# Down projection of an expert layer: odd tiles accumulate in the gate projection's PSUM tiles

**Profile.** How to read it: one execution, slowest core, us unless ns; L and a number is a source line. 1 busy time by engine, 2 the same in 40 slices (tenths; PEclk the granted TensorE clock), 3 DMA queues, 4 the chain that set the end, 5 groups by cost and what they waited for, 6 DMA issues and landing times. The chain is left out here.

```text
span 4367.6 us, 49506 instructions; the slowest of 8 cores (4351.2 to 4367.6 us)
## 1 busy us (share of the span) xinstructions
PE 3229.4 (74%) x14195; PEld 1295.9 (30%) x14408; DVE 1193.8 (27%) x3454; ACT 949.9 (22%) x1948; POOL 173.4 (4%) x202
## 2 busy tenths in 40 slices
PE   3444433456867884999847989798988979899896
PEld 1222222112212121211123434343443434344342
DVE  3444455234232114111141111211221122122216
ACT  0000000333634661666501101010110101011010
POOL 0000000000000000000011001010000101000000
PEclk8777756555555555555558999999999999999999
DMA  4110022100000000000036334041433304143101
GB/s 71 34 34 29 29 82 63 32 8 15 1 13 10 1 1 22 1 1 1 1 46 73 29 41 39 12 54 15 51 30 41 38 12 56 15 51 30 27 1 78
DMA packets 217583, 129.89 MB, mean 30 GB/s; under 512 B 191200, under 2 KB 191200, under 8 KB 217328
## 3 DMA queue, kind: packets, MB, share of 16 engines
q0 software_dynamic: 203504, 76.36, 15.4%
q1 hardware_dynamic: 13824, 50.34, 3.6%
HBM read 192.51 MB, written 8.39 MB: 46 GB/s over the span
## 5 line engine op out<-in xcount | busy, mean ns | idle before, releaser
L809 PE MATMUL pD<-wd_sb,ht 128*128 128x512 bf16 x2760 | 624.6, 379 | 200.6 <-DVEq L827 189.4
L488 PE MATMUL pAV<-PT,Vs 128*65 128x512 bf16 (+3 forms) x1280 | 624.5, 563 | 105.2 <-DVEq L539 55.0
L467 ACT ACTIVATE PT<-pS 128x512 bf16<-128x512 f32 (+3 forms) x1280 | 612.8, 530 | 384.7 <-PE pS L457 372.5
L780 PE MATMUL pG<-xfT,wg_sb 128*128 128x512 bf16 x2759 | 661.3, 380 | 25.3 <-DMA wg_sb<-w_gate 22.4
L790 PE MATMUL pU<-xfT,wu_sb 128*128 128x512 bf16 x2760 | 660.6, 379 | 3.0
L796 ACT ACTIVATE sG<-pG 128x512 bf16<-128x512 f32 x352 | 210.1, 597 | 1723.6 <-PE pG L780 1723.6
L799 DVE TENSOR_TENSOR ht<-sG,pU 128x512 bf16<-128x512 bf16 x352 | 242.1, 688 | 993.8 <-PE pU L790 993.8
L809 PEld LDWEIGHTS pD<-wd_sb,ht 128*128 128x128 bf16 x2816 | 266.2, 97 | 559.1 <-issue 256.5
L780 PEld LDWEIGHTS pG<-xfT,wg_sb 128*128 128x128 bf16 x2816 | 275.7, 98 | 355.3 <-issue 23.9
L790 PEld LDWEIGHTS pU<-xfT,wu_sb 128*128 128x128 bf16 x2816 | 275.8, 98 | 333.0 <-issue 1.4
L457 PE MATMUL pS<-LQT,JLKT 6*128 6x512 bf16 (+3 forms) x1280 | 357.9, 537 | 4.5 <-ACT PT L467 2.2
(11 more groups left out here) (113 smaller groups left out, 1415.3 us busy)
## 6 DMA issues: line engine op xcount, KB each, us to landing
wg_sb<-w_gate POOLq DMA_DIRECT2D x88, 256.0 KB, 4.4
wu_sb<-w_up POOLq DMA_DIRECT2D x88, 256.0 KB, 5.3
wd_sb<-w_down POOLq DMA_DIRECT2D x8, 2816.0 KB, 19.7
xa<-x_kv SPq DMA_DIRECT2D x32, 512.0 KB, 3.6
xa<-xq SPq DMA_DIRECT2D x16, 512.0 KB, 3.4
xa<-xq_prev SPq DMA_DIRECT2D x16, 512.0 KB, 3.5
xqr<-xq SPq DMA_DIRECT2D x16, 512.0 KB, 3.5
out_q<-outst SPq DMA_DIRECT2D x16, 512.0 KB, 2.6
```

Of the source, the lines that this page charges most:

```text
L467: P.emit("scalar", lambda s, sb=sb, off=off, pslot=pslot, ncols=ncols: s.activation(PT[pslot][:, 0:ncols], pS[sb][:, off:512], AF.Exp, bia ...
L488: return te.matmul(pAV[hb][:, off:512], Vs[:, kc, h, :], PT[pslot][:, 0:ncols], start=(kc == 0), stop=(kc == K - 1))
L780: ins = te.matmul(pG[gi][:], wg_sb[:, hc * 8 + dc, :], xfT[:, dc, tc * 512:(tc + 1) * 512], start=(dc == 0), stop=(dc == 7))
L809: ins = te.matmul(pD[:, nb * 512:(nb + 1) * 512], ht_sb[:, hc, t * 128:(t + 1) * 128], wd_sb[:, hc, nb * 512:(nb + 1) * 512], start=(hc == ...
```

**Old kernel.**

| | before |
|---|---|
| median of 3 executions | 4478.72 us (4368.36 to 4595.93) |
| the profiled execution's own time | 4369.25 us |
| span of the profile (slowest core) | 4367.6 us |
| spans of the 8 cores | 4351.2 to 4367.6 us |
| TensorE matmuls busy | 3229.4 us (74%) |
| VectorE busy | 1193.8 us (27%) |
| ScalarE busy | 949.9 us (22%) |
| down matmuls (L809) | 624.6 us busy, 200.6 us idle before them |
| gate and up matmuls (L780, L790) | 661.3 and 660.6 us busy, 25.3 and 3.0 us idle before them |

**Task.**

```python
x = layernorm(x + attention(x, W1_q, W2_q, W1_k, W2_k, W_v, b_v, W_o, b_o))   # 16 heads, causal
x = layernorm(x + moe(x, w_router, w_gate, w_up, w_down))

def moe(x, ...):                       # T tokens, D = 1024, E = 8 experts, H = 1408
    comb = ...                         # (T, E): top-2 router weights, zero for the others
    g = jnp.einsum('td,edh->eth', xf, w_gate)
    u = jnp.einsum('td,edh->eth', xf, w_up)
    h = jax.nn.silu(g) * u
    out_e = jnp.einsum('eth,ehd->etd', h, w_down)
    return jnp.einsum('etd,te->td', out_e, comb)
```

**Modification.** Odd token tiles of the down projection are accumulated in pG0 (columns 0 to 511) and pG1 (columns 512 to 1023), even tiles in pD as before. A down round waits for the addition of the round before the last. VectorE adds an odd tile in two halves; in the last expert the two row sums are joined by a drain and a small add. The first gate round of each expert but the first waits for all additions of the expert before.

```diff
+            st3 = sbD("st3", [128, 1], F32)
...
-                        P.emit("tensor", gmm,
-                               waits=[("wg", 16 * NHC * (e + 1)), ("xft", XFT_ALL),
-                                      ("sg", P.val("sg") - 1)], inc="gmm")
+                        gwaits = [("wg", 16 * NHC * (e + 1)), ("xft", XFT_ALL),
+                                  ("sg", P.val("sg") - 1)]
+                        if e and hc == 0 and tc == 0:
+                            gwaits.append(("acc", 16 * e))
+                        P.emit("tensor", gmm, waits=gwaits, inc="gmm")
...
+                    odd = t % 2 == 1
+                    if odd:
+                        def dmm(te, t=t):
+                            ins = None
+                            for hc in range(NHC):
+                                ins = te.matmul(pG0[:], ht_sb[:, hc, t * 128:(t + 1) * 128],
+                                                wd_sb[:, hc, 0:512],
                                                 start=(hc == 0), stop=(hc == NHC - 1))
+                                ins = te.matmul(pG1[:], ht_sb[:, hc, t * 128:(t + 1) * 128],
+                                                wd_sb[:, hc, 512:1024],
+                                                start=(hc == 0), stop=(hc == NHC - 1))
+                            return ins
+                    else:
...
                     P.emit("tensor", dmm,
-                           waits=[("wd", 16 * (e + 1)), ("hm", HM_E), ("acc", P.val("acc"))],
+                           waits=[("wd", 16 * (e + 1)), ("hm", HM_E),
+                                  ("acc", max(0, P.val("acc") - 1))],
                            inc="dmm")
-                    if e == NE - 1:
+                    if odd:
+                        if e == NE - 1:
+                            P.emit("vector", lambda v, e=e, t=t: v.scalar_tensor_tensor(
+                                acc_t[:, t, 0:512], pG0[:], comb_t[:, t, e:e + 1], acc_t[:, t, 0:512],
+                                ALU.mult, ALU.add, accum_out=st2[:, 0:1]),
+                                waits=[("dmm", P.val("dmm"))])
+                            P.emit("vector", lambda v, e=e, t=t: v.scalar_tensor_tensor(
+                                acc_t[:, t, 512:1024], pG1[:], comb_t[:, t, e:e + 1], acc_t[:, t, 512:1024],
+                                ALU.mult, ALU.add, accum_out=st3[:, 0:1]))
+                            P.emit("vector", lambda v: v.drain())
+                            P.emit("vector", lambda v: v.tensor_add(st2[:, 0:1], st2[:, 0:1], st3[:, 0:1]))
+                        else:
...
+                    elif e == NE - 1:
```

More of the change, by code:

```diff
@@ L804, in build_program @@
                 for t in range(NSLOT):
[L805 to L811, removed]
-                                                start=(hc == 0), stop=(hc == NHC - 1))
-                        return ins
+                    odd = t % 2 == 1
@@ new lines, in build_program, with dmm @@
+                    if odd:
[4 more added lines that the diff above has]
+                                                wd_sb[:, hc, 0:512],
+                                                start=(hc == 0), stop=(hc == NHC - 1))
+                                ins = te.matmul(pG1[:], ht_sb[:, hc, t * 128:(t + 1) * 128],
[3 more added lines that the diff above has]
+                    else:
+                        def dmm(te, t=t):
+                            ins = None
+                            for hc in range(NHC):
+                                for nb in range(2):
+                                    ins = te.matmul(pD[:, nb * 512:(nb + 1) * 512],
+                                                    ht_sb[:, hc, t * 128:(t + 1) * 128],
+                                                    wd_sb[:, hc, nb * 512:(nb + 1) * 512],
+                                                    start=(hc == 0), stop=(hc == NHC - 1))
+                            return ins
@@ L814, in build_program @@
                     P.emit("tensor", dmm,
-                           waits=[("wd", 16 * (e + 1)), ("hm", HM_E), ("acc", P.val("acc"))],
+                           waits=[("wd", 16 * (e + 1)), ("hm", HM_E),
+                                  ("acc", max(0, P.val("acc") - 1))],
                            inc="dmm")
-                    if e == NE - 1:
+                    if odd:
[10 more added lines that the diff above has]
+                        else:
+                            P.emit("vector", lambda v, e=e, t=t: v.scalar_tensor_tensor(
+                                acc_t[:, t, 0:512], pG0[:], comb_t[:, t, e:e + 1], acc_t[:, t, 0:512],
+                                ALU.mult, ALU.add),
+                                waits=[("dmm", P.val("dmm"))])
+                            P.emit("vector", lambda v, e=e, t=t: v.scalar_tensor_tensor(
+                                acc_t[:, t, 512:1024], pG1[:], comb_t[:, t, e:e + 1], acc_t[:, t, 512:1024],
+                                ALU.mult, ALU.add))
+                    elif e == NE - 1:
```

**Estimate beforehand.** TensorE was taken to set the expert stage's pace up to the last expert, where VectorE takes over. Terms 183 - 12 + 12 = 183 us off the profiled 4369 us led to a prediction of 4187 us, range 4168 to 4320 us.

**After the run.** The edit saved 4.0% of the run time.

| | before | changed |
|---|---|---|
| executions timed | 10 | 10 |
| median | 4368.78 us | 4193.03 us |
| all executions | 4367.42 to 4739.23 us | 4189.51 to 4560.34 us |
| ratio to before, 95% interval | | 0.9596 [0.9584, 0.9609] |

In 4 of the 10 timed executions of either kernel the cores of one die or of both were granted a lower TensorE clock and took longer; the comparisons, here and in the experiments, leave such executions out, the profiled one of the changed kernel (4269.36 us) is so affected on die 0 and is read on die 1 (cores 4 to 7), and the median of 3 in the front of this document, 4478.72 us, held two of them. The time fell by 4.0%, some 176 us.

What follows compares the result with a forecast made beforehand.

Steps and rivals of the forecast that it cites:

- All three terms of the sum: Expert stage: 183 us from shorter down rounds, minus 12 us for a new gate wait, plus 12 us in the last expert.
- the shorter rounds of seven experts: Down projection: a round takes 4.74 us instead of 6.48, gaining 1.74 us; 15 rounds of seven experts give 183 us.
- the new wait: Next expert's first gate matmul waits for the last odd addition, seven times about 1.7 us: minus 12 us.
- the last expert: VectorE becomes the limit there; mean 5.7 us a tile instead of 6.48, gaining 0.8 us over 15 rounds, 12 us.
- the risk named: Expert stage: near-pauseless TensorE granted mean clock 0.9 instead of 1.00, costing about 200 us, giving 4,390 us; slower: chance 0.02.

**Why the prediction was right, and what of it was off.**

The forecast was 4187 us, a gain of 183 us (4.2%) from 4369 us, which makes 4186 us; the changed kernel took 4193.03 us at the median, a ratio of 0.9596 [0.9584, 0.9609], a gain of about 176 us. The direction and the mechanism held. All three terms of the sum came out a little worse than forecast, by the trace of core 5: the shorter rounds of seven experts by under 1 us, the new wait by 1 us, the last expert by 5 us. No error hid another.

**The main cause: TensorE no longer waits for the addition of the tile just finished.** Before, each of the 128 down rounds filled the one pD, and 120 of them waited for VectorE, 189.4 us in all. With a second accumulator these waits are gone but for 12 in the last expert, 11.3 us in all. Putting only the wait back, with the second accumulator and the split additions kept, gave 4392.74 and 4394.40 us: the whole gain is lost, and 26 to 28 us more, against the 4366.48 us of the kernel before in the same series. So neither the other banks nor the two half additions bring any time; they only make it possible to drop the wait.

**The round: right.** The forecast took 22 matmuls at the 0.216 us of an unbroken stretch, so 4.74 us for a round in place of 6.48 us. The trace after has 4.75 us, 1.73 us less than before. Reading the gain from start to start was what mattered: the 1.56 us of idle time shown before a round would have given 164 us for the 105 rounds of seven experts (15 in each), not 183 us, since matmuls also overlap at their ends when no gap parts them.

**The new wait at an expert's start: right in kind, sized 1 us low.** The next expert's first gate matmul has to wait until the last odd tile has been added; forecast was seven times 1.7 us, 12 us. The trace has seven waits, 11.8 us in all, plus 0.17 us of lost overlap each, 13 us together. With even and odd tiles swapped, so that the gate's tiles are free one round earlier, the stretch that holds seven experts became 12.7 us shorter, 1755.8 in place of 1768.5 us, and the kernel took 4178.40 us, a gain of 188 us on the 4366.48 us of the kernel before in the same series. Seven experts so gained 169.2 us by the trace of one core, where 171 was forecast (183 - 12).

**The last expert: the limit was right, the gain mis-sized.** The forecast said that VectorE's chain, which there holds a tile's addition and layer norm, would take over at a mean of 5.7 us a tile and give 12 us back. It did take over, at 5.81 us (5.62 even, 6.01 odd), and 7.0 us came back: from the last gate matmul to the end it took 107.3 us, before 114.3. That is 7.0 us in place of 12, and three things make the 5 us:

- The pace, 0.11 us a tile slower than estimated, took 15 x 0.11 = 1.7 us. Of the 1.04 us that VectorE had idled for TensorE, a gap of 0.19 us stays ahead of each addition, so an even tile takes 6.48 - 1.04 + 0.19 = 5.63 us (5.62 measured) and not 5.4. An odd one costs 0.39 us more, where 0.5 was estimated.
- Multiplying the pace by 15 left out the slower first tiles (6.83 and 6.36 us between the first three additions). From the first addition to the last it was 89.2 us where 15 x 5.81 is 87.2; before it was 97.6 us, where 15 x 6.48 is 97.2. That makes 1.6 us.
- The last addition starts 9.8 us before the span's end, where it was 8.5 us before the change: 1.3 us. Of these 0.4 us are the split addition of the last tile, which is now an odd one (5.06 against 4.68 us to the start of VectorE's last instruction, the scaling of the output). The other 0.9 us lie behind that start (4.71 against 3.77 us) and are not the split's: with the tiles swapped, so that the last one is again added in one piece, it is 4.78 us, and with the last expert kept as before 3.87 us. What takes them the traces do not show.

That VectorE's chain is the limit was shown by leaving the layer norm out: the tiles then came every 4.75 us, and the stretch from the last gate matmul to the end fell from 107.3 to 86.2 us. With the last expert kept as in the kernel before it was 115.1 us, and the kernel took 4196.24 and 4197.13 us.

**The clock: the risk named did not come.** The forecast's way to a slower kernel was a lower granted clock under a TensorE that hardly ever pauses. In three windows of 400 us on core 5 the matmuls are busy 394 to 396 us, and the granted clock is 1.00, as it was before with 357 to 370 us busy. Both are the upper level, 2.4 GHz. Before, the gap of 1.56 us in every down round did not lower it either. The Trainium skill, page "TensorE: Matmul & The Clock Gate", section "A second HAM failure mode: psum-queue depth-cycling", describes a kernel whose short idles between groups of matmuls made the clock oscillate; in this kernel the trace does not show that. So the change paid by the wait alone and not by the clock as well.

**What to carry to other kernels.**

Where one accumulator is filled, drained by another engine and filled again, look for PSUM tiles that are idle in that phase: here a second accumulator hid the whole addition, as the draining engine's time for a tile (1.4 us) is well below the filling engine's (4.75 us). Price it from start to start of a round, not by the idle column; then look who needs the borrowed tiles next, and let the last tile of the phase be the one in the tile that nobody else needs. That choice alone was worth 13 us in the seven experts. In a phase where the draining engine does more work for each tile, as in the last expert with its 5.81 us a tile, the gain ends at that engine's own chain.

**What the runs showed of the hardware.**

- VectorE's additions from pD took the same 1.28 us while TensorE filled pG0 and pG1 as they had while TensorE stood still, and the 22 matmuls of such a round took 4.75 us, where 22 at the pace of a gate and up stretch take 4.74 us. The Trainium skill, page "PSUM — Partial Sum Buffer", section "Summary: rules for kernel authors", says to target a different bank when PSUM is read while a matmul runs; this trace shows such overlap without a price.
- Splitting an addition of 128x1024 into two of 128x512 costs little: 1.40 us against 1.28 us.
- The Trainium skill, page "TensorE: Matmul & The Clock Gate", section "HAM oscillation — how this bites in real kernels", reports of a matmul kernel for few rows (M=128) that "Adding PSUM double-buffering gave no further gain". Here the second accumulator gave 4.0%, because each round ended in an exposed wait of 1.56 us.
